# Four edits in a three-stage residual kernel: a shorter statistics fold, another split of the depthwise taps, earlier u loads and stores issued by ScalarE

**Trace summary.** How to read it: one execution, slowest core, us unless ns; L and a number is a source line. 1 busy time by engine, 2 the same in 40 slices (tenths; PEclk the granted TensorE clock), 3 DMA queues, 4 the chain that set the end, 5 groups by cost and what they waited for, 6 DMA issues and landing times. The chain is left out here.

```text
span 5667.0 us, 67162 instructions
## 1 busy us (share of the span) xinstructions
PE 5208.1 (92%) x18136; PEld 3155.5 (56%) x18136; DVE 4342.4 (77%) x5293; ACT 3725.1 (66%) x5012; POOL 2141.6 (38%) x1429
## 2 busy tenths in 40 slices
PE   2888888886999999997699999999999999999999
PEld 1333333332555555563256666666666666666777
DVE  8555555418999999966888888888888888888833
ACT  1333333346787777755678787787887878878744
POOL 0000000018777777732333433333333333333354
PEclk9999999998999999998899999999999999999999
DMA  9999999842333333326999999999999999999986
GB/s 369 379 382 373 375 375 366 351 142 71 107 110 107 105 107 108 107 86 240 336 388 401 396 401 398 390 402 387 400 392 379 394 388 399 398 391 390 399 292 228
DMA packets 829594, 1729.83 MB, mean 305 GB/s; under 512 B 50064, under 2 KB 587152, under 8 KB 718608
## 3 DMA queue, kind: packets, MB, share of 16 engines
q1 hardware_dynamic: 755472, 1389.81, 67.2%
q10 hardware_dynamic: 73728, 335.58, 14.4%
HBM read 1050.95 MB, written 674.23 MB: 304 GB/s over the span
## 5 line engine op out<-in xcount | busy, mean ns | idle before, releaser
L1115 POOL TENSOR_TENSOR y_lo<-y_centred_tile,y_hi 128x1024 fp32r<-128x1024 f32 x512 | 1040.0, 2052 | 1727.9 <-ACT y_centred_tile L1457 1413.8
L1336 PE MATMUL blur_psum<-y_hi,band_hi 128*128 128x512 f32 x4096 | 1127.8, 417 | 8.8 <-DVE y_tile L1204 7.4
L1319 PE MATMUL conv_psum<-u_in,w_conv 128*128 128x512 f32 x2048 | 977.0, 621 | 100.5 <-DMA u_in<-u_scratch 69.0
L1336 PE MATMUL blur_psum<-y_lo,band_hi 128*128 128x512 f32 x4096 | 1041.9, 396 | 7.5 <-POOL y_lo L1115 7.1
L1336 PEld LDWEIGHTS blur_psum<-y_hi,band_hi 128*128 128x128 f32 x4096 | 764.9, 188 | 278.7 <-issue 100.7
L1336 PEld LDWEIGHTS blur_psum<-y_lo,band_hi 128*128 128x128 f32 x4096 | 769.4, 188 | 200.7 <-POOL y_lo L1115 16.5
L1176 DVE TENSOR_TENSOR pair_sums<-gelu_out,conv_psum 128x512 f32<-128x512 f32 x960 | 614.2, 684 | 308.7 <-ACT conv_psum L1427 308.6
L1427 ACT ACTIVATE gelu_out<-conv_psum,bn_shift,bn_scale 128x512 f32<-128x512 f32 x512 | 398.1, 777 | 555.8 <-PE conv_psum L1319 532.6
L1204 DVE SCALAR_TENSOR_TENSOR y_tile<-blur_psum,rstd_all,y_tile 128x1024 f32<-128x1024 f32 x512 | 639.6, 1277 | 159.5 <-PE blur_psum L1336 152.2
L1319 PEld LDWEIGHTS conv_psum<-u_in,w_conv 128*128 128x128 f32 x2048 | 401.2, 199 | 553.0 <-issue 412.9
L608 POOL TENSOR_TENSOR tap_products<-tap_products 128x512 f32<-128x512 f32 x512 | 653.4, 1276 | 43.3 <-ACT tap_products L869 6.7
(11 more groups left out here) (172 smaller groups left out, 5643.9 us busy)
## 6 DMA issues: line engine op xcount, KB each, us to landing
x_tile<-x SPq DMA_DIRECT2D x256, 1024.0 KB, 10.0
y_scratch<-x_tile ACTq DMA_DIRECT2D x256, 1024.0 KB, 8.5
y_tile<-y_scratch SPq DMA_DIRECT2D x512, 512.0 KB, 10.9
out<-y_tile SPq DMA_DIRECT2D x512, 512.0 KB, 10.4
x_stream<-x SPq DMA_DIRECT2D x192, 1024.0 KB, 11.3
x_resident<-x SPq DMA_DIRECT2D x160, 1024.0 KB, 11.2
z_scratch<-z_tile ACTq DMA_DIRECT2D x256, 256.0 KB, 7.1
z_in<-z_scratch SPq DMA_DIRECT2D x256, 256.0 KB, 3.0
```

The costliest lines, as they stand in the source:

```text
L1115: nc.gpsimd.tensor_tensor(y_lo[:, h, part, 2:2 + W], y_c[:, part, :], y_hi[:, h, part, 2:2 + W].bitcast(F32), ALU.subtract).then_inc(s_lo, 1)
L1319: nc.tensor.matmul(cv[s][:], w[:, s * C:(s + 1) * C], u_t[:, k % US, :], start=True, stop=True).then_inc(s_mm, 1)
L1336: ins = nc.tensor.matmul(bl[t][:, 2 * c:2 * c + 2, :], wt[:, kw, :], y[:, h, ch:ch + 2, kw:kw + W], start=(m == 0 and kw == 0), stop=(m == ...
```

**Timings so far.**

| | before |
|---|---|
| time, median of 3 | 5658.86 us (5644.84 to 5668.61) |
| profiled execution | 5669.07 us, span 5667.0 us |
| PE busy | 5208.1 us (92%) |
| DVE busy | 4342.4 us (77%) |
| ACT busy | 3725.1 us (66%) |
| POOL busy | 2141.6 us (38%) |
| 1600 to 2000 us (mixing, full) | PE 393.56 of 400 us, 108 GB/s |
| 3600 to 4000 us (last loop, middle) | PE 395.34 of 400 us, ACT 318.09 us, 395 GB/s |

**Reference program.**

```python
# x: (8, 128, 256, 256) float32
def _L0_conv_ref(x, ...):
    ll, lh, hl, hh = haar_dwt(x)
    h = jnp.concatenate([ll, lh, hl, hh], axis=1)
    h = gelu(batchnorm(conv1x1(h, w_c1, b_c1), bn1_g, bn1_b))   # 512 -> 128 channels, 128 x 128 pixels
    res = h
    o = dwconv3x3(h, dw_w, dw_b)
    o = layernorm_chw(o, gn_g, gn_b)
    o = conv1x1(gelu(conv1x1(o, pw1_w, pw1_b)), pw2_w, pw2_b)
    h = gelu(batchnorm(conv1x1(o + res, w_c2, b_c2), bn2_g, bn2_b))   # 128 -> 512 channels
    return haar_idwt(h[:, :C], h[:, C:2 * C], h[:, 2 * C:3 * C], h[:, 3 * C:])

# _gn: group norm without weights, 32 groups of 4 channels
# _L1_conv_ref: depthwise 4x4 blur, padding (2, 1)
x = x + _L0_conv_ref(_gn(x), ...)
x = x + _L1_conv_ref(_gn(x), kernel)
```

**Change tried.** The fold in stage one takes its statistics in two parts (the first 28 chunks early, the last 4 late), averages them with one pair of accumulating matmuls, and TensorE computes the bias product behind the first chunk. In the mixing stage the first 36 steps split the taps 4, 3, 2 over TensorE, VectorE and ScalarE, the others keep 2, 4, 3, and the ScalarE products go round six slots of one ring. In the last loop the load of u for unit k + 1 is issued where that of unit k was. The result's stores are issued by ScalarE, two units earlier than SyncE did. To make room, "quarter" is set up later and small columns share memory.

```diff
-LINKS1 = 5
+LINKS1 = 6
+EARLY = CH1 - 4
...
+            nc.vector.tensor_scalar(g_early[:], g4[:], EARLY / CH1, None, ALU.mult).then_inc(s_prep, 1)
+            nc.vector.tensor_scalar(g_late[:], g4[:], 1.0 - EARLY / CH1, None, ALU.mult).then_inc(s_prep, 1)
...
+            def columns(b, late):
+                first, last = (EARLY, CH1) if late else (0, EARLY)
+                per = CW // BANK
+                dve.wait_ge(s_stat, b * CH1 + last)
+                nc.vector.memset(waiter[:], 0.0)
+                at = 2 if late else 0
+                nc.vector.bn_aggr(cols[:, at:at + 2], stats[:, first * per:last * per, :].rearrange(
+                    "p a b -> p (a b)")).then_inc(s_agg, 1)
+                dve.wait_ge(s_agg, b * 2 + 1 + late)
+                nc.vector.scalar_tensor_tensor(cols[:, at + 1:at + 2], cols[:, at:at + 1], cols[:, at:at + 1],
+                                               cols[:, at + 1:at + 2], ALU.mult, ALU.add).then_inc(s_mv, 1)
             def fold(b):
...
+                columns(b, 1)
                 ch = Chain(dve, s_link, b * LINKS1)
-                dve.wait_ge(s_avg, b * 2 + 1)
-                ch.link(nc.vector.tensor_copy(kp["x_gmean"][:, bass.ds(b, 1)], small[:, 0:1]))
-                ch.link(nc.vector.tensor_copy(kp["x_cmean"][:, bass.ds(b, 1)], mv[:, 0:1]))
-                ch.link(nc.vector.tensor_tensor(d[:], mv[:, 0:1], small[:, 0:1], ALU.subtract))
-                ch.link(nc.vector.scalar_tensor_tensor(d[:], d[:], d[:], mv[:, 1:2], ALU.mult, ALU.add))
+                dve.wait_ge(s_avg, b + 1)
                 ch.link(nc.vector.tensor_copy(negb[:], small[:, 0:1]))
-                nc.vector.tensor_copy(mv[:, 1:2], d[:]).then_inc(s_mv, 1)
-                dve.wait_ge(s_avg, b * 2 + 2)
-                nc.vector.tensor_scalar(ve[:], small[:, 1:2], EPS, None, ALU.add).then_inc(s_ve, 1)
+                ch.link(nc.vector.scalar_tensor_tensor(d[:], negb[:], negb[:], small[:, 1:2],
+                                                       ALU.mult, ALU.subtract))
+                nc.vector.tensor_scalar(ve[:], d[:], -1.0, EPS, ALU.mult, ALU.add).then_inc(s_ve, 1)
...
                 dve.wait_ge(s_rs, b + 1)
                 nc.vector.tensor_scalar(w_f[:], w_ph[:], rs[:], None, ALU.mult).then_inc(s_fold, 1)
...
                 fold(b)
-                for q in range(CH1):
+                count(b + 1, 0, False)
+                fold_bias(b)
+                for q in range(1, CH1):
                     count(b + 1, q, False)
+                    if q == EARLY - 1:
+                        columns(b + 1, 0)
...
                 pe.wait_ge(s_mv, b * 2 + 2)
-                nc.tensor.matmul(small[:, 1:2], g4[:], mv[:, 1:2], start=True, stop=True).then_inc(s_avg, 1)
+                nc.tensor.matmul(small[:, 0:2], g_early[:], cols[:, 0:2], start=True, stop=False)
+                nc.tensor.matmul(small[:, 0:2], g_late[:], cols[:, 2:4], start=False, stop=True).then_inc(s_avg, 1)
                 pe.wait_ge(s_fold, b + 1)
-                for p in range(4):
-                    ins = nc.tensor.matmul(small[:, 2:3], w_f[:, p, :], negb[:], start=(p == 0), stop=(p == 3))
-                ins.then_inc(s_bmm, 1)
...
+                    if q == 0:
+                        for p in range(4):
+                            ins = nc.tensor.matmul(small[:, 2:3], w_f[:, p, :], negb[:], start=(p == 0), stop=(p == 3))
+                        ins.then_inc(s_bmm, 1)
...
-PE_TAPS = 2
-ACT_TAPS = 3
-DVE_TAPS = TAPS - PE_TAPS - ACT_TAPS
+ENTER_TAPS = (4, 3, 2)
+STEADY_TAPS = (2, 4, 3)
+PE_MOST = 4
+PR_SLOTS = 6
+def split_of(e):
+    return ENTER_TAPS if e < LEAVE - LAG_DW else STEADY_TAPS
...
-                if e >= 2:
-                    act.wait_ge(s_oo, e - 1)
-                for n in range(ACT_TAPS):
+                for n in range(split_of(e)[2]):
+                    i = ACT_BEFORE[e] + n
+                    if i >= PR_SLOTS:
+                        e0, n0 = PRODUCTS[i - PR_SLOTS]
+                        if n0 == 0:
+                            act.wait_ge(s_oo, e0 + 1)
+                        else:
+                            act.wait_ge(s_add, ADD_BEFORE[e0] + n0)
...
-LAG_STORE = AHEAD3 + LAG_BLUR + 1
-LAG_SEAM = LAG_STORE + 2
+LAG_STORE = LAG_BLUR + 1
+LAG_SEAM = AHEAD3 + LAG_BLUR + 3
...
-            def load_unit(b, k):
+            def load_unit(b, phase, k):
                 sp.wait_ge(s_sq, b * UNITS + k + 1)
-                sp.dma_start(u_t[:, k % US, :],
-                             uv[bass.ds(b, 1), :, k * UW:(k + 1) * UW].rearrange("b c n -> c (b n)")
-                             ).then_inc(s_u[k % US], 16)
+                if phase == FIRST and k == US - 1:
+                    sp.wait_ge(s_mm, 16 + 4)
+                for i in range(k + 1 if k else 0, min(k + 2, UNITS)):
+                    sp.dma_start(u_t[:, i % US, :],
+                                 uv[bass.ds(b, 1), :, i * UW:(i + 1) * UW].rearrange("b c n -> c (b n)")
+                                 ).then_inc(s_u[i % US], 16)
...
+            def store_group(b, k):      # now in the ScalarE program, behind the split of unit k
+                g = k - LAG_STORE
+                n = group_at(b, MIDDLE, k, LAG_STORE)
+                for t in range(2):
+                    act.wait_ge(s_ev, b * (2 * NG) - 2 * NG + 2 * g + t + 3)
+                    act.dma_start(ov[bass.ds(n * GRP, GRP), t * 128:(t + 1) * 128, :].rearrange("c p w -> p c w"),
+                                  y_t[:, g % YS, t]).then_inc(s_st[g % YS], 16)
```

More of the change, by code:

```diff
@@ L106, in build @@
         bn2_d = sbk("bn2_shift", [128, 4])
+        quarter = sbk("quarter", [128, 128])
         ll_sum = sbk("ll_sum", [128, B, 32])
@@ L176, in phase_conv1 @@
         t_ab = zt[:, 1, 0:4 * C].rearrange("p (s o) -> p s o", o=C)
-        mv = sb("x_mean_var", [128, 2])
+        g_early = sb("group_average_early", [128, C])
+        g_late = sb("group_average_late", [128, C])
+        cols = sb("x_columns", [128, 4])
+        cm = sb("channel_mean_now", [128, 1])
         waiter = sb("waiter1", [128, 1])
@@ L194, in phase_conv1 @@
         s_link = sem("vector_link1")
-        s_mv = sem("channel_stats_ready")
+        s_mv = sem("channel_columns_ready")
+        s_agg = sem("chunks_aggregated")
         s_avg = sem("group_average_ready")
@@ L333, in fold, with fold_bias @@
+                ch.link(nc.vector.tensor_scalar(cm[:], cm[:], 1.0 - EARLY / CH1, None, ALU.mult))
+                ch.link(nc.vector.tensor_copy(kp["x_cmean"][:, bass.ds(b, 1)], cm[:]))
+                ch.link(nc.vector.tensor_copy(kp["x_gmean"][:, bass.ds(b, 1)], negb[:]))
                 dve.wait_ge(s_rs, b + 1)
                 nc.vector.tensor_scalar(w_f[:], w_ph[:], rs[:], None, ALU.mult).then_inc(s_fold, 1)
+                assert ch.n == LINKS1
+            def fold_bias(b):
                 dve.wait_ge(s_bmm, b + 1)
@@ L339, in fold @@
                 nc.vector.tensor_scalar(bias[:], small[:, 2:3], -1.0, None, ALU.mult).then_inc(s_bias, 1)
[L340 removed]
             for q in range(CH1):
                 count(0, q, True)
+                if q == EARLY - 1:
+                    columns(0, 0)
             with dve.Fori(0, B - 1) as b:
                 fold(b)
[L346 removed]
+                count(b + 1, 0, False)
+                fold_bias(b)
+                for q in range(1, CH1):
                     count(b + 1, q, False)
+                    if q == EARLY - 1:
+                        columns(b + 1, 0)
             fold(B - 1)
+            fold_bias(B - 1)
         @block.tensor
@@ L439 @@
 Z_SLOTS = 3
+DVE_BEFORE = [0]
+ACT_BEFORE = [0]
+ADD_BEFORE = [0]
+for step in range(ALL2):
+    DVE_BEFORE.append(DVE_BEFORE[-1] + split_of(step)[1])
+    ACT_BEFORE.append(ACT_BEFORE[-1] + split_of(step)[2])
+    ADD_BEFORE.append(ADD_BEFORE[-1] + split_of(step)[2] - 1)
+PRODUCTS = [(e, n) for e in range(ALL2) for n in range(split_of(e)[2])]
 def phase_mix(nc, kp, pw1, pw2, const, z_d, u_d):
@@ L452, in phase_mix @@
         z_in = sb("z_in", [128, Z_SLOTS, BANK])
-        diag = sb("tap_diagonals", [128, PE_TAPS, C])
+        diag = sb("tap_diagonals", [128, PE_MOST, C])
         w1 = sb("pw1_weights", [128, C])
@@ L457, in phase_mix @@
         v_t = sb("gelu1_out", [128, 2, BANK])
-        products = sb("tap_products", [128, 2, ACT_TAPS, BANK])
+        products = sb("tap_products", [128, PR_SLOTS, BANK])
         u_t = sb("u_tile", [128, 4, BANK])
@@ L464, in phase_mix @@
         t = sb("small_columns", [128, 10])
-        bn1_a = sb("bn1_scale", [128, 1])
-        bn1_d = sb("bn1_shift", [128, 1])
-        b1 = sb("pw1_bias", [128, 2])
+        bn1_a, bn1_d, b1 = (kp["z_sq"][:, 0:1], kp["z_sq"][:, 1:2], kp["z_sq"][:, 2:4])
         band_hi, band_lo, sband_hi, sband_lo = kp["bands"]
         KR = kp["KR"]
-        band = products[:, 0, 0, :].rearrange("p (k m) -> p k m", m=128)
-        sband = products[0:96, 0, 1, 0:192].rearrange("p (k m) -> p k m", m=48)
```

(63 more changed lines are left out.)

16 lines of the change are left out of this document (5 added, 11 removed).

**After the run.** Run time went down by 0.81%.

The changed kernel takes 5607.45 us (median of four, 5603.23 to 5612.93), the kernel before 5658.98 us (median of four with it): ratio 0.9919, 95% interval 0.9904 to 0.9933. The medians are 51.5 us apart, against a forecast of 51; the ratio makes it 46 us, and its interval 38 to 54 us.

The account below looks back on a forecast made before the run. Stage one mostly limited by DMA, the mixing stage's filling by GpSimd and VectorE, its full part by TensorE, the first pass's units floored by VectorE; 12 + 23 + 16 = 51 us off 5659 us gives 5608 us, range 5575 to 5645 us.

Parts of the forecast that it names:

- u loads one unit earlier: Last loop's first pass: TensorE waits 67.5 us for u_in; at most 1 us of a unit can go, half counted, 16 us.
- taps split 4, 3, 2: Filling of the mixing stage: the step falls from about 3.85 to 3.2 us over 36 steps, 23 us.
- stores by ScalarE: Middle passes of the last loop: TensorE is over 98% busy, so the moved stores gain nothing there.
- shorter fold: Stage one: about 20 us of TensorE's time goes, DMA-limited batches give part back, so 12 us counted.
- the half: Last loop's first pass: of at most 1 us per unit half is counted, loads and stores being near full rate; 16 us.
- The failed step: Filling of the mixing stage: TensorE's four taps take at most 4 x 0.73 = 2.9 us in a step.
- The feared loss: Last loop: ScalarE's two stores a unit hold TensorE up 0.3 us in each of 224 units, 67 us, ending at 5675 us.

**Why the prediction was right in its sum, and where its terms were off.**

The time came as forecast, 5607.45 us against 5608 us. The main cause of the gain is two parts of the change: the u loads issued one unit earlier, which shorten the last loop's first pass (241.7 to 223.5 us in the means of the traces), and the other split of the depthwise taps, which shortens the mixing stage (1355.0 to 1339.0 us). The fold and the moved stores seem to give 3 to 9 us each, and no run sets either apart from nothing beyond doubt. "Middle passes" are here the seven stretches of the last loop between its group-norm tables, in which it both convolves and blurs. The terms, from the stage lengths of ten traces and from kernels with one part put back (in brackets by the ratios to the kernel before, which were taken in the same group of runs):

| part | forecast | stage, old and new code, mean of traces | with this part put back the kernel took |
|---|---|---|---|
| u loads one unit earlier | 16 us | first pass 241.7 (three) and 223.5 (seven), 18 us | 5622.1 us, 14.6 more (10) |
| taps split 4, 3, 2 | 23 us | mixing 1355.0 (four) and 1339.0 (five), 16 us | 5620.6 us, 13.2 more (11) |
| stores by ScalarE | 0 us | middle 2538.6 (three) and 2532.0 (seven), 7 us | 5615.9 us, 8.5 more (3) |
| shorter fold | 12 us | stage one 1244.4 (four) and 1238.6 (five), 6 us | 5614.3 us, 6.9 more (4) |
| sum | 51 us | 47 us | 43 us (28) |

**The first pass of the last loop, the largest part.** The forecast said that a unit of 7.2 us can fall to VectorE's 6.2 us at most, and counted half of that. The mechanism held. In the kernel before TensorE stood 67.5 us waiting for u; with the loads a unit earlier 36.1 us, and where it still waits it is often for VectorE. Units went from 7.00 us (16 of VectorE's instructions, 30 units apart, start between 2617.2 and 2827.3 us) to 6.08 us (2594.2 to 2776.5 us), with stretches at 5.91 us where VectorE has no gap over 0.1 us. VectorE's floor is below the 6.2 us that the sum of single durations gave, since its instructions overlap by up to 0.1 us each. Between these two traces nearly all of the gap closed, but they overstate it: 26.7 us. With late loads the pass took 251.7, 238.9 and 234.5 us in three traces (units of 7.00, 6.58 and 6.48 us), with early ones 221.4 to 225.2 us in seven. Late loads make the pass long, and by a different amount each time. The 16 us lie near the mean of 18 us in part by luck: the half was a guess, taken of a unit that was one of the longest. VectorE need not be the only limit that is left: the profile gives the DMA engines a busy share of 0.86 to 0.98 over most of this pass in the kernel before and of 0.94 to 1.01 in the changed one, and no run parts the two.

**The filling of the mixing stage, mis-sized.** The forecast capped TensorE's four taps at 4 x 0.73 = 2.9 us and expected steps of 3.2 us. The failed step is that product: it took a tap for one matmul instruction, but the trace before has 1024 of them for 256 steps of two taps, two for each tap. Back to back they come every 0.42 us (48 in 20 us), so four taps are 20 / 6 = 3.3 us, above VectorE's 2.95 us. The step fell from 3.8 us, GpSimd's pace with three additions of 1.27 us, to 3.33 us, TensorE's pace: 36 x 0.46 = 17 us, not 23. With TensorE's fourth tap left out and computed by nobody, steps took 2.86 us with VectorE busy 19.30 of 20 us, and the stage took 1320.1 us against 1341.3 us: TensorE was the limit. With the old split put back the stage took 1354.2 us, as long as before.

**The fold, half of the forecast and not settled.** The forecast took about 20 us of TensorE's time to go, out of the 12.0 us of waiting for the second average and the 12.5 us of bias products (small products with the folded weights) in front of a batch's first chunk, and counted 12 us of them because batches limited by DMA give part back. Two things in this are wrong. The bias products are moved, not saved: behind the first chunk they still take TensorE 7.6 us in eight folds. And the one chain that is left makes TensorE wait 2.2 to 2.3 us for the folded weights at a fold instead of 1.4 us. Over all eight folds the time from the first average to the first new chunk was 41.1 us in the kernel before and 22.6 to 32.5 us, 29.4 us in the mean, in five traces with the new fold; with the 7.6 us behind it the new fold saves about 4 us of TensorE's time. The stage shortened by about 6 us in the means, while those five traces of the same code spread over 17 us, from 1229.2 to 1246.5 us. What limits the stage else is the same with either fold: TensorE waits 110 to 119 us for x_stream, and DMA moves 374 to 382 GB/s. In the trace of the changed kernel TensorE also waited 19.1 us for ScalarE to empty z_psum, where it waited 0.5 us before; with the bias products ahead of the first chunk again it was 3.3 us, but the kernel took 5616.7 us, as with the whole old fold (5614.3 us), so that order costs nothing that these runs show. How much of the 6 us is real stays open, since the intervals with the fold and without it overlap.

**The stores, which the forecast gave nothing.** The feared loss, TensorE held up because ScalarE has the stores to issue, did not come: TensorE waited 1.4 us for ScalarE's gelu in the middle passes before and after. The forecast had the middle passes gain nothing because TensorE is over 98% busy there. They were 5.4 us shorter: in the middle of the loop it is mostly about 365.2 us from one pass's tables to the next, but two such stretches of the kernel before took 368.6 and 367.6 us. Why those two were longer is not shown: ScalarE waits for no load of y in them. SyncE issued loads and stores in program order and stood at the stores, waiting for VectorE, 83.1 us in the middle passes before; with the stores moved it has none there. But a stand of that size did no harm in the changed kernel with the stores put back on SyncE: 74.0 us, and middle passes of 2531.2 us. Only in the kernel before with the u loads alone moved does a trace show the whole chain: SyncE stood there 128.2 us, ScalarE waited 72.0 us for loads of y, and the middle passes took 2546.8 us. With the stores by ScalarE seven traces lie between 2530.8 and 2534.5 us. The stores moved alone gave 11 us (ratio 0.9981, interval 0.9970 to 0.9992), and part of that may be the spread of the first pass. So that the stores' wait costs time now and then is a reading that fits, not one that is shown. The Trainium skill, DMA: Bandwidth & Descriptors, section Anatomy of one DMA — SWDGE (gpsimd) path, says that a semaphore wait happens on the sequencer that issues the DMA, ahead of dispatch; the trace agrees, with SyncE's 83.1 us. The same page of the Trainium skill, section Issuing engines are not separate DMA queues, says that a second issuing engine saves only the sequencer's time; the rate in the middle passes agrees, 394 GB/s before and 397 after. That time was large here. A store's issue took SyncE 1.80 us (median) and takes ScalarE 0.45 us; from 2880 to 5300 us all of SyncE's DMA instructions add up to 2069 of 2420 us before, 976 us of them stores, and to 784 us after. With the stores put back they are 2053 us again, without longer middle passes, so the room on SyncE is not shown to be worth time either.

So the sum was right by luck in its terms: 7 us too much for the split and 6 us too much for the fold met some 7 us for the stores and 2 us for the u loads that were not counted, and the stage means leave 4 of the 51 us unexplained.

**What to carry to other kernels.**

Before capping an engine's new load, count its instructions in one step of the stage as the profile lists them: a float32 matmul that the program writes once stood there twice (1024 instructions for 512 products), and this moved the limit from VectorE's 2.95 us to TensorE's 3.33 us. Where one queue issues both loads and stores in program order, a store's wait for a result is a wait of every load behind it, and the issues themselves fill the queue (2069 of 2420 us here); giving the stores to an engine with idle time cost nothing here and may have gained a few us. Work that is moved behind another piece is not saved: count only the waiting that it ends. For parts worth under half a per cent, compare stage lengths over several traces: a load that arrives late makes its stage longer by a different amount in each run.

**What the runs showed that was not expected.**

- Stage one, limited by DMA, took 1229.2 to 1246.5 us in five traces of the same code; the mixing stage at one split stayed within 5.3 us (1336.0 to 1341.3), and the end took 270.5 to 271.1 us in all ten traces.
- VectorE's work of a unit, listed as 2.29, 1.22 and 2.47 us (5.98 us in sum; the last are four instructions of 0.68 us), follows in 5.91 us.
- The issue of the same store took SyncE 1.80 us (median) beside its loads, and ScalarE 0.45 us.
- Two kernels with one part each on the kernel before gained 12 us (u loads) and 11 us (stores); these are by the ratios, by the medians of the same group 6.5 and 7.5 us. With the stores still on SyncE the earlier u loads came with middle passes of 2546.8 us in one kernel's trace and of 2531.2 us in another's, so one trace does not say that the two parts need each other.
